# Attention's eight iterations written out, its padding fill split over them, and the first maxima turned earlier

### What does this kernel compute?

```python
h = _L0_tok_ref(x, tok_weight, tok_scales)
h = h + _L0_attn_ref(_layernorm(h), Wq, Wk, Wv, Wo, bo)
h = h + _L0_ffn_ref(_layernorm(h), ...)      # 8 experts, top 2, and a shared one
h = h + _L1_attn_ref(_layernorm(h), w_in, w_out, beta)
h = h + _L1_ffn_ref(_layernorm(h), ...)      # 8 experts, top 2
# attention, for each head:
s = q @ k.T / sqrt(16); m = max(s, axis=-1); e = exp(s - m)
out = (e @ v) / (sum(e, axis=-1) + 1e-8)
```

### What was edited?

The hardware loops of TensorE, ScalarE and VectorE become Python loops over eight iterations. The fill of the expert buffer becomes eight transfers, each behind its iteration's maxima. The first turn of maxima moves from behind the 26th score block to behind the 21st. Three memsets move from GpSimd to VectorE.

```diff
     def on_gpsimd(pool):
-        nc.gpsimd.memset(mem.vst[:, :, :, :, DH:DH + 1], 1.0).then_inc(filled, 1)
-        pool.wait_ge(filled, 1)
-        nc.gpsimd.memset(mem.vst[:, :, :, :, DH + 1:32], 0.0).then_inc(filled, 1)
-        pool.wait_ge(filled, 2)
-        nc.gpsimd.memset(mem.MP[:, :, :], 0.0).then_inc(filled, 1)
         pool.wait_ge(ids_in, 16)
     def on_vector(dve):
         link = step_counter(dve, step)
+        nc.vector.memset(mem.vst[:, :, :, :, DH:DH + 1], 1.0).then_inc(filled, 1)
+        nc.vector.memset(mem.vst[:, :, :, :, DH + 1:32], 0.0).then_inc(filled, 1)
+        nc.vector.memset(mem.MP[:, :, :], 0.0).then_inc(filled, 1)
         dve.wait_ge(const_in, 16)
...
+    FIRST_TURN = MH + 4
     def iterations(body, engine):
-        body(0, 0)
-        with engine.Fori(0, 2) as r:
-            for s in (1, 2, 3):
-                body(3 * r + s, s % 3)
-        body(NIT - 1, (NIT - 1) % 3, last=True)
+        for it in range(NIT):
+            body(it, it % 3, last=(it == NIT - 1))
...
+            def fill_rows(it):
+                j0, j1 = it * NRT // NIT, (it + 1) * NRT // NIT
+                pad = mem.const[:, None, K_PAD:K_PAD + ROW]
+                sp.dma_start(mem.rows[0][j0 * P:j1 * P, :].rearrange("(j p) c -> p j c", p=P),
+                             pad.broadcast_to([P, j1 - j0, ROW])).then_inc(mem.pads_in, 16)
+                if it == 0:
+                    sp.dma_start(mem.rows[1][T:T + TRASH, :], mem.const[:, K_PAD:K_PAD + ROW]).then_inc(mem.pads_in, 16)
...
                     load_operands(sp, mem, it + 2)
-                if it == 0:
-                    pad = mem.const[:, None, K_PAD:K_PAD + ROW]
-                    sp.dma_start(mem.rows[0].rearrange("(j p) c -> p j c", p=P),
-                                 pad.broadcast_to([P, NRT, ROW])).then_inc(mem.pads_in, 16)
-                    sp.dma_start(mem.rows[1][T:T + TRASH, :], mem.const[:, K_PAD:K_PAD + ROW]).then_inc(mem.pads_in, 16)
                 for G in (2 * it + 1, 2 * it + 2):
                     if G < 2 * NIT:
                         max_rows(G)
+                fill_rows(it)
...
-                                    pe.wait_ge(qk_in[(s + 1) % 3], slot_value(it, s))
+                                    pe.wait_ge(qk_in[(s + 1) % 3], 192 * ((it + 1) // 3 + 1))
...
                 score_block(n // MH, 0, n % MH, first_pair(n))
-            turn_max(0, 0, 6)
+                if n == FIRST_TURN:
+                    turn_max(0, 0, 6)
             scores_t(0, 0, 0, 0)
-            body(0, 0)
-            with nc.tensor.Fori(0, 2) as r:
-                for s in (1, 2, 3):
-                    slot_fill[s % 3] = 192 * (r + ((s + 1) // 3) + 1)
-                    body(3 * r + s, s % 3)
-            body(NIT - 1, (NIT - 1) % 3, last=True)
+            iterations(body, nc.tensor)
             turn_out(2 * NIT - 1, 1)
...
-            pool.wait_ge(mem.pads_in, 32)
+            pool.wait_ge(mem.pads_in, 16 * (NIT + 1))
```

More of the change, by code:

```diff
@@ L563, in normalise @@
                 nc.vector.tensor_tensor(
-                    mem.ao[:, bass.ds(it // 2, 1), 4 * qb:4 * qb + 4, bass.ds((it % 2) * 64, 64)].rearrange(
-                        "p o q (h d) -> p (o q) h d", h=HG),
+                    mem.ao[:, it // 2, 4 * qb:4 * qb + 4, (it % 2) * 64:(it % 2) * 64 + 64].rearrange(
+                        "p q (h d) -> p q h d", h=HG),
                     o[:, :, :, 0:DH],
@@ L670, in body @@
                         times_v(it, s, qb, u0 + 1)
[L672 to L679, removed]
             front["tensor"](pe)
```

### Where does the old version spend its time?

The page is one execution under the profiler, slowest core; times in us unless marked ns, Lnnn a source line. Parts: engine busy times, 40 slices in busy tenths (PEclk is TensorE's granted clock), DMA queues, the critical chain, the costliest instruction groups (busy, mean ns, idle before and its releaser), DMA issues. The chain is left out here.

```text
span 1411.2 us, 22052 instructions
## 1 busy us (share of the span) xinstructions
PE 1219.3 (86%) x7532; PEld 741.3 (53%) x7533; DVE 705.8 (50%) x1307; ACT 491.0 (35%) x958; POOL 252.0 (18%) x257
## 2 busy tenths in 40 slices
PE   4976899999999997879981969824999999999996
PEld 2511233322333253545540423514999999999995
DVE  6685688886888337236656668671111111111111
ACT  2514577766777742123321542311111111111110
POOL 5020000000000002722335000021222222222221
PEclk9958899999999998989995989956999999999999
DMA  4639033302300040222216000525667666766661
GB/s 119 181 100 307 15 41 47 47 6 44 47 2 3 1 162 1 111 73 81 86 50 226 0 1 1 194 84 207 224 210 234 225 205 212 235 221 205 217 233 24
DMA packets 57950, 165.15 MB, mean 117 GB/s; under 512 B 8433, under 2 KB 38321, under 8 KB 51603
## 3 DMA queue, kind: packets, MB, share of 16 engines
q1 hardware_dynamic: 46214, 142.89, 31.6%
q0 software_dynamic: 11664, 21.32, 6.8%
HBM read 133.90 MB, written 31.20 MB: 117 GB/s over the span
## 5 line engine op out<-in xcount | busy, mean ns | idle before, releaser
L549 DVE TENSOR_REDUCE NM<-banks 128x1 f32<-128x1024 f32 x256 | 300.6, 1218 | 86.7 <-PE banks L595 85.3
L529 ACT ACTIVATE arena<-banks 128x512 f32<-128x512 f32 x512 | 266.6, 603 | 119.7 <-PE banks L626 117.4
L1430 PE MATMUL banks<-arena 128*128 128x128 f32 x2496 | 287.5, 276 | 1.2 <-DVE arena L1371 1.2
L1430 PEld LDWEIGHTS banks<-arena 128*128 128x128 f32 x2496 | 284.3, 193 | 1.4 <-ACT arena L1323 1.4
L1456 PE MATMUL banks<-arena 128*128 x780 | 182.4, 381 | 2.5 <-DVE arena L1391 1.1
L1371 DVE TENSOR_TENSOR arena<-arena,banks 128x1024 f32<-128x1024 f32 x39 | 47.6, 1221 | 265.3 <-PE banks L1430 265.3
L626 PE MATMUL banks<-arena 99*128 99x512 bf16 x512 | 155.2, 389 | 25.9 <-DMA arena<-max_rows 22.9
L595 PE MATMUL banks<-arena 96*128 96x512 bf16 x512 | 171.6, 409 | 6.1 <-DMA arena<-qk_parts 3.4
L1456 PEld LDWEIGHTS banks<-arena 128*128 128x128 f32 x780 | 142.2, 190 | 21.4 <-issue 5.3
L635 PE MATMUL banks<-arena 128*32 128x512 f32 x1024 | 146.5, 612 | 0.0
L1323 ACT ACTIVATE arena<-banks 128x256 f32<-128x256 f32 x78 | 29.4, 377 | 290.7 <-PE banks L1411 290.1
(11 more groups left out here) (187 smaller groups left out, 1135.3 us busy)
## 6 DMA issues: line engine op xcount, KB each, us to landing
arena<-in_gu SPq DMA_DIRECT2D x39, 2048.0 KB, 7.6
arena<-qk_parts SPq DMA_DIRECT2D x96, 128.0 KB, 5.9
arena<-in_dn SPq DMA_DIRECT2D x8, 1024.0 KB, 11.7
qk_parts<-arena SPq DMA_DIRECT2D x16, 384.0 KB, 3.1
rows<-const SPq DMA_DIRECT2D x1, 5304.0 KB, 30.7
arena<-rows SPq DMA_DIRECT2D x39, 136.0 KB, 2.1
arena<-in_w SPq DMA_DIRECT2D x1, 4608.0 KB, 16.2
arena<-parts SPq DMA_DIRECT2D x8, 512.0 KB, 7.8
```

Source lines behind the costliest of these rows:

```text
L529: nc.scalar.activation(mem.e[:, u % 4, j * N:(j + 1) * N], mem.ps[:, pair_of(unit_mod(s, qb, u)).start + j, :], ACT.Exp).then_inc(exp_done, 1)
L549: nc.vector.tensor_reduce(mem.NM[:, qb, mb:mb + 1], mem.ps[:, pair, :], AX.XY, ALU.max, negate=True).then_inc(ms_free, 1)
L1430: ins = nc.tensor.matmul(at, mem.gu[:, p, k, f * P:(f + 1) * P], xgT[:, p, k, :], start=(k == 0), stop=(k == KD - 1))
```

### How fast was the old version?

| what | value |
|---|---|
| median of the runs | 1410.8 us |
| the profiled execution's own time | 1413.03 us |
| its span | 1411.2 us |
| busy in the span | PE 1219.3, DVE 705.8, ACT 491.0 us |
| PE busy, stretch 345 to 472 us | 127.00 of 127.00 us, clock 1.00 |
| PE busy, stretch 165 to 330 us | 162.06 of 165.00 us, clock 0.98 |
| PE busy, stretch 127 to 146 us | 0.33 of 19.00 us, clock 0.61 |
| PE clock, 92 to 103.4 us | 0.50 |
| PE clock, 103.4 to 108.5 us | 0.62 |
| PE clock, 320 to 324 us | 0.50 |
| the fill of the expert buffer, one transfer | 5304 KB, 30.7 us from issue to landing |
| GpSimd's last of the first four operations on the maxima | starts at 90.94 us, 0.22 us long |
| first gather on GpSimd | starts at 3.38 us; the memset ahead of it starts at 2.40 us, 0.31 us long |
| SyncE's last operand load ahead of the fill | issued by 111.4 us |

### What did the forecast say?

TensorE was taken to set attention's time, outside two stops and a slow first stretch. Gains of 3.2 + 18.7 + 1.7 - 0.5 + 2.9 + 2.5 + 0.3 = 28.8 us gave 1382 us, range 1378 to 1388.

### What happened to the run time?

Change in run time: -1.5%.

| | before | changed |
|---|---|---|
| median | 1411.26 us (4 runs) | 1388.12 us (4 runs, 1386.46 to 1391.49) |
| profiled execution: own time, span | 1413.03, 1411.2 us | 1391.49, 1389.7 us |
| mean granted TensorE clock of the profiled execution | 0.925 | 0.931 |

The ratio of the changed kernel to the kernel before is 0.9853, 95% interval 0.9834 to 0.9872: 23.1 us by the medians. The forecast was 1382 us, range 1378 to 1388: the measured median lies 0.1 us above the range.

A forecast was written before the change was run, and what follows sets the result against it.

The forecast's parts named there:

- the stop: Attention, TensorE's idle before the unit at 145.92: claimed to go, 18.7 us plus 1.7 half clock, less 0.5 operand load.
- the first turn moved forward: Attention's start: maxima turned after block 20, so the first unit waits only for VectorE's 25th maximum; 3.2 us gained.
- gathers that start at once when the ids are in: The gathers, which start once the ids have arrived: claimed to gain some 0.3 us.
- the third: Attention loop's back edge: written out there is no jump, gaining 2.9 us idle and about 2.5 us of clock.
- the later stages: Everything behind attention: claimed unchanged, since the fills end long before the scatter.

### Why 23 us came where 29 were forecast

The main cause of the gain is the padding fill. Before, one transfer of 5304 KB stood in SyncE's queue ahead of the maxima of attention's second half; a further small one held SyncE for 24.81 us behind it, and TensorE idled 18.67 us for those maxima. In the changed kernel the small one takes 0.50 us and stands behind the maxima. With the fill split and moved behind the maxima, and nothing else changed, the kernel took 1394.16 us, 16.5 us less than before (ratio 0.9879, 0.9848 to 0.9910), and the whole change brings 23.1 us. No run moved the fill without splitting it, so which of the two was needed stays open.

The forecast put the stop at 18.7 us plus 1.7 us of half clock, less 0.5 for an operand load that stays ahead. That step held: from the first unit to the turn of the first output the changed kernel gained 20.2 us.

The forecast of 3.2 us for the first turn moved forward held in its mechanism: the first unit's last wait is the one for VectorE's maxima that was named. The size looks better than it is. The first unit starts 3.7 us earlier (99.67 for 103.41), but 1.1 us of that was there at the first score block, which starts between 69.6 and 71.4 us in the seven traces whatever the kernel. From that block to the first unit it took 29.7 us in the four kernels with the earlier turn and 32.3 to 32.7 in the three without, so the turn gave 2.6 to 3.1 us. What the forecast did not see is that the earlier turn is also needed for the stop to vanish. It starts the expert weights and operands 5.8 us earlier (95.97 us, against 101.78 with the fill split alone), and without it TensorE still waited 2.32 us for the second half's maxima, until 129.95 us.

The 0.3 us for gathers that start at once when the ids are in is not there. The first gather starts at 3.48 us, and before at 3.38. In the changed kernel the trace names the ids' transfer as what it waits for, so the memsets ahead of it had cost nothing there.

The step that failed is the third: that the loops written out give back the back edge, 2.9 us of idle time and 2.5 us of half clock, and cost nothing. The first half is true: the stop is gone, and it had cost 6.1 us, more than the 5.4 of the forecast. But written out, each half of attention takes 24.06 us, and in the loop it took 23.58. Twelve halves were in the loop, so 12 x 0.48 = 5.8 us were lost against the back edge's 6.1. The forecast had put this loss at nothing. With the loops written out and nothing else changed the kernel took 1411.50 us beside 1411.02, a ratio of 1.0004 (0.9994 to 1.0013). With the loops put back into the changed kernel it took 1388.49 us beside 1388.12.

The cause of the slower pace is shown. ScalarE's first exponential of each unit has two waits, one for TensorE's scores and one for an older product that is long done. The instruction carries one, and the other stands ahead of it as an instruction of its own. In the loop the late wait, for the scores, was on the exponential. Written out, the same source put it on the instruction ahead, and ScalarE started 0.49 us behind the scores where it was 0.43. TensorE waits for those exponentials once in each pair of units, so the pair takes 2.94 us where it took 2.88. With the two waits swapped in the source, and all else as in the changed kernel, a half took 23.56 us and the kernel 1382.89 us. With the older wait left out, since TensorE's order implies it, it took 1382.72 us, the same. In the changed kernel's trace the stand-alone wait itself is at 310.57 us, 0.43 us behind the scores as the exponential was in the loop, and the exponential starts 0.06 us behind it. Why a ready exponential takes those 0.06 us behind a wait that has ended no run shows. The Trainium skill's "Perfetto Trace Analysis", section "DVE / Act Engine Instruction (TENSOR_ADD, Activation, etc)", has an instruction decoded first and then waiting in a queue for its own semaphores. If a stand-alone wait held the decoding of what stands behind it, that would fit the 0.06 us; that it does is not shown here.

The evidence was in the trace of the kernel before, since its first and last iterations were straight code already. TensorE's products there start 2.94 us apart (152.42 and 155.36 us), and in the loop 2.88 us apart (306.33 and 309.21). The forecast read the written-out iteration ahead of the loop for stops, found none, and did not ask for its pace.

The Trainium skill says in "Runtime: NRT & Kernel Launch", section "Instruction fetch mechanics", that a taken branch outside the fetched window stops execution for a fetch, and that this is one reason why kernels prefer full unrolling where possible. A stop at the back edge is in this case's traces, 2.94, 2.80 and 2.58 us; that it is such a fetch no run shows. The preference held here only with the waits in the right order: written out, the kernel took 1388.12 us beside 1388.49 with loops, and 1382.89 with the waits swapped.

The remainder is the later stages, which the forecast held unchanged. In the profiled execution of the changed kernel the output projection behind attention starts 25.7 us earlier (490.3 for 516.0) and the last matmul of the experts' largest group only 21.6 us earlier (1369.4 for 1391.0), with the same code in between. For the same 5179 matmuls TensorE was busy 755.6 us, at a mean clock of 0.91, where it had been 750.9 at 0.92. That execution was the slowest of the four timed ones, at mean clock 0.931 and span 1389.7 us; the fastest had 0.939 and 1384.6 us. In the kernel without the older wait, at 0.938, the same two points were 34.3 and 34.1 us earlier than before. That kernel has the whole change too, so the 4 us go with TensorE's clock in one execution and are not put down to the change. The Trainium skill's "TensorE: Matmul & The Clock Gate", section "What's actually happening", says that the point where the clock rises varies from run to run of one kernel; the mean clocks of the four executions, 0.931 to 0.939, agree.

### What carries over to other kernels?

Ask of each large transfer what stands behind it in the same queue: one that nobody needs soon belongs behind the small ones that someone waits for (here it was moved and cut in pieces together). When control flow is written out, compare the pace of the loop body with that of the straight copies in the trace, not only their stops; if an instruction has two waits, look in the compiled stream that the one which ends last is the one it carries. Read the price of a loop's back edge as its idle time for certain, and the half clock behind it as a part that can stay away: it came in two of three executions here.

### What did the runs show of the hardware?

A wait of ScalarE that ends last costs about 0.06 us more on an instruction of its own than on the activation it guards (0.49 against 0.43 us from the scores' start), and here that was 0.48 us for each half of attention, 7.2 to 7.7 us over all of them.

The loop's back edge stopped TensorE for 2.94, 2.80 and 2.58 us in three kernels with the same loop. In the first two TensorE's clock then stood at 0.50 (1.2 GHz), from 320 to 324 and from 301 to 305 us, and the edge cost 6.1 and 5.8 us in all; in the third it stayed at 1.00 (2.4 GHz) from 296 to 300 us and the edge cost 2.6 us.

SyncE was held for 24.81 us at one small transfer issued right behind one of 5304 KB. Issued behind one of about 0.5 MB instead, it took 0.50 us.
